# A ring of 24 places in place of 16 for gathered expert results

### What does this kernel compute?

```python
x = x + attn_a(layernorm(x), w_qkv, w_out, q_gain)
x = x + ffn(layernorm(x), router_w, router_bias, wg, wu, wd, swg, swu, swd)
x = x + attn_b(layernorm(x), Wqkv, Wproj, bproj)
x = x + ffn(layernorm(x), router_w, router_bias, wg, wu, wd, swg, swu, swd)

def ffn(...):                      # E = 64 experts of width 64, each token goes to K = 4
    logits = flat @ router_w
    scores = softmax(logits)
    _, topk_idx = top_k(logits + router_bias, K)
    comb = scores of the chosen experts, divided by their sum, 0 elsewhere
    g = silu(einsum('nd,edf->nef', flat, wg)); u = einsum('nd,edf->nef', flat, wu)
    routed = einsum('ne,nef,efd->nd', comb, g * u, wd)
    shared = a gated network of width 512 for every token
    return routed + shared
```

### What does the change do?

The ring gets 24 places, three batches' worth. Places 0 to 11 lie in `spill` and 12 to 15 in `tables` as before, and 16 to 23 in `weights[0]`, the memory of the first attention's weights. There are 12 semaphores in place of 16, one for two neighbouring places (the two tiles of a batch for the same one of the four experts), and VectorE waits once for both gathers.

```diff
-GRING = 2 * TB * K
+GB = 3
+GRING = GB * TB * K
...
-        gring = [spill[:, D * i:D * (i + 1)] for i in range(12)] + [tables[:, D * i:D * (i + 1)] for i in range(GRING - 12)]
+        gring = [spill[:, D * i:D * (i + 1)] for i in range(12)] + [tables[:, D * i:D * (i + 1)] for i in range(4)] + [weights[0][:, D * i:D * (i + 1)] for i in range(8)]
...
-        g_in = [signal(f"g_in{i}", 16 * NT * K // GRING) for i in range(GRING)]
+        g_in = [signal(f"g_in{i}", 16 * TB * len(range(i // K, B, GB))) for i in range(GB * K)]
...
-                                                ).then_inc(g_in[n % GRING].sem, 16)
+                                                ).then_inc(g_in[n % GRING // TB].sem, 16)
...
-                    dve.wait_ge(*g_in[i * TB * K + m](run, 16 * (b // 2 + 1) if isinstance(b, int) else (b - i + 2) * 8))
+                    if tt == 0:
+                        dve.wait_ge(*g_in[i * K + k](run, 16 * TB * (b // GB + 1)))
...
-                        combine(0, b, b % 2, range(0, 6))
+                        combine(0, b, b % GB, range(0, 6))
...
-                        combine(r, b, b % 2)
+                        combine(r, b, b % GB)
```

More of the change, by code:

```diff
@@ L1368, in _ @@
                             late_add(0, EARLY + 1)
-                        combine(0, b, b % 2, range(6, TB * K))
+                        combine(0, b, b % GB, range(6, TB * K))
                         batch_norm(b)
@@ L1676, in _ @@
                     late_gate(r, EARLY + 1, 0)
-                    combine(r, 2, 0)
+                    combine(r, 2, 2)
                     late_gate(r, EARLY + 1, 1)
-                    combine(r, 3, 1)
+                    combine(r, 3, 0)
                     late_add(r, EARLY + 1)
                     for b in range(4, B):
-                        combine(r, b, b % 2)
+                        combine(r, b, b % GB)
                 dve.drain()
```

### What does the profiler show before the change?

One profiled execution on the slowest core, in us unless ns is written; L12 is line 12 of the kernel. 1 busy time (PEld: TensorE's weight loads), 2 busy tenths in 40 slices (PEclk: granted clock), 3 DMA queues, 4 the chain that ended last, 5 costly groups with the idle time before them and its releaser, 6 DMA issues. The chain is left out here.

```text
span 1217.2 us, 23699 instructions
## 1 busy us (share of the span) xinstructions
PE 920.7 (76%) x7450; PEld 692.7 (57%) x7450; DVE 706.3 (58%) x2262; ACT 465.0 (38%) x978; POOL 497.3 (41%) x575
## 2 busy tenths in 40 slices
PE   6987999988625979983586899997658298998430
PEld 5764666677514767862475455576536177786320
DVE  7879888665806334543365889757544633454243
ACT  3653565521000544651365578831101054564000
POOL 2002344364551323317471343448374332332756
PEclk9997999998767999997698799998767688999665
DMA  7496999299723798734259678209121479984434
GB/s 245 82 174 107 257 230 259 73 274 261 199 78 99 229 268 257 252 129 117 70 146 199 118 110 118 37 12 287 52 100 58 128 218 263 270 246 143 122 94 121
DMA packets 159162, 197.86 MB, mean 163 GB/s; under 512 B 17376, under 2 KB 137696, under 8 KB 155872
## 3 DMA queue, kind: packets, MB, share of 16 engines
q1 hardware_dynamic: 105920, 101.96, 36.9%
q0 software_dynamic: 22848, 68.18, 17.7%
q10 hardware_dynamic: 30272, 26.22, 7.2%
HBM read 132.86 MB, written 90.18 MB: 183 GB/s over the span
## 5 line engine op out<-in xcount | busy, mean ns | idle before, releaser
L944 ACT ACTIVATE tmp<-ps 128x256 f32<-128x256 f32 (+1 forms) x344 | 155.6, 477 | 130.7 <-PE ps L891 58.3
L525 POOL DMA_INDIRECT xd<-big,slot x128 | 126.7, 990 | 100.0 <-DVE slot L1511 62.3
L1074 ACT ACTIVATE tmp<-ps 128x384 f32<-128x384 f32 (+1 forms) x256 | 134.8, 543 | 61.8 <-PE ps L696 38.3
L564 POOL DMA_INDIRECT spill<-yd,slot x96 | 97.0, 1011 | 56.2 <-DVE X L1220 27.4
L477 POOL COPY arena<-negmax 24x2048 bf16<-24x2048 bf16 x32 | 60.5, 1890 | 134.2 <-ACT negmax L944 91.2
L605 PE MATMUL ps<-arena 96*128 96x256 bf16 (+1 forms) x512 | 96.9, 275 | 16.9 <-DVE tmp L1289 7.9
L634 PE MATMUL ps<-xt,weights 128*128 128x256 f32 x256 | 70.0, 434 | 45.6 <-issue 24.6
L693 PE MATMUL ps<-arena 120*128 120x256 bf16 (+1 forms) x512 | 100.6, 263 | 0.5 <-ACT tmp L1074 0.2
L1648 DVE SCALAR_TENSOR_TENSOR tmp<-tmp,ps 128x128 f32<-128x128 f32 x128 | 36.8, 287 | 101.4 <-ACT tmp L1143 101.0
L1116 ACT ACTIVATE tmp<-ps 128x512 f32<-128x512 f32 x24 | 14.2, 597 | 212.0 <-remote 120.5
L891 PE MATMUL ps<-ident,big 128*128 128x128 f32 x512 | 73.8, 289 | 21.1 <-DVEq L298 13.0
(11 more groups left out here) (198 smaller groups left out, 1988.6 us busy)
## 6 DMA issues: line engine op xcount, KB each, us to landing
big<-xd POOLq DMA_DIRECT2D x128, 256.0 KB, 4.7
arena<-parts SPq DMA_DIRECT2D x192, 128.0 KB, 5.4
xd<-zero SPq DMA_DIRECT2D x8, 2048.0 KB, 13.8
spill<-in_we SPq DMA_DIRECT2D x128, 128.0 KB, 3.1
yd<-tmp POOLq DMA_DIRECT2D x64, 256.0 KB, 3.1
yd<-tmp ACTq DMA_DIRECT2D x64, 256.0 KB, 3.5
arena<-in_we SPq DMA_DIRECT2D x8, 1024.0 KB
yd<-zero SPq DMA_DIRECT2D x8, 1024.0 KB
```

Source lines behind the costliest of these rows:

```text
L525: pool.indirect_dma_start(xd[:, :], bass.IndirectOffsetOnAxis(ap=slot[:, i, k:k + 1], axis=0), xn_all[:, i, :], None).then_inc(scattered.s ...
L564: pool.indirect_dma_start(gring[n % GRING], None, yd[:, :], bass.IndirectOffsetOnAxis(ap=slot[:, b * TB + m % TB, m // TB:m // TB + 1], ax ...
L944: return act.activation(dst, src, ACT.Copy)
L1074: act.activation(prob[h % 8][:, 0:n], ps[2 + h % 2][:, 0:n], ACT.Exp).then_inc(exp_ready.sem, 1)
```

### How long did it take before?

| | before |
|---|---|
| time, median of 3 runs | 1201.97 us (1198.4 to 1208.67) |
| the profiled execution, span | 1217.2 us |
| TensorE busy | 920.7 us (76%) |
| VectorE busy | 706.3 us (58%) |
| GpSimd busy | 497.3 us (41%) |
| ScalarE busy | 465.0 us (38%) |
| gathers into the ring (line 564) | 128, in two stretches |

### Faster or slower?

The kernel now needs 1.2% more time.

The changed kernel takes 1214.86 us (median of 15 runs, 1209.19 to 1222.17) against 1202.05 us (median of 15, 1195.03 to 1210.1) for the kernel before. The ratio is 1.0118 with a 95% interval of 1.009 to 1.0146: it is slower by 11 to 18 us, and above the range of the prediction.

The account below looks back on a forecast made before the run. VectorE keeps up with GpSimd's gathers unless held, so a deeper ring should recover the last stretch's pause: -7.8, +0.4 and about +1 us sum to -6.4 us, of which -5 us was taken. Predicted 1197 us, range 1189 to 1205.

Parts of the forecast that it names:

- Where a ring matters: In both gather stretches: one gather per 1.25 us, VectorE adds in 0.41 to 0.48 us; depth matters only when VectorE is held.
- The step that failed: Last stretch: eight more places, 10 us of gathers, cover GpSimd's pause at the full ring; -7.8 us, showing in full.
- The middle stretch: VectorE's 14.38 us idle for ScalarE there was counted as 0, because that chain isn't made of gathers.
- The shared semaphore: At the last pair of gathers, the first addition must wait for the second gather: one addition, +0.4 us.
- The further +1 us: At the head of the first stretch, early batches wait for gathers under the shared semaphore: about +1 us.
- The traced execution: Whole kernel: timed run 15 us shorter than profiled, so untraced pauses may be shorter; -5 us taken of the -6.4 us sum.
- The other side: Both pauses: gather traffic holds other engines until the ring fills; middle up to 10 us longer; 1212 us; slower chance 0.08.

Follow-up runs that it names:

- 15 runs: Not a labelled run but a count: 15 timed runs of the changed kernel (24 places, shared semaphores), median 1214.86 us, against the kernel before, 1202.05 us.

### Why was the prediction wrong?

**Main cause.** The deeper ring lets GpSimd issue eight more gathers before it has to stop, and while gathers stream, TensorE's completions reach ScalarE and VectorE late. In the last stretch (from the first gather of the second pass to the last addition) the tanh of ScalarE, for which VectorE waits, began 32.6 us after its matmuls in place of 21.8 us. With the distance that GpSimd may run ahead put back to 16, and the 24 places and shared semaphores kept, the kernel took 1202.29 us (ratio to the kernel before 0.9995, 0.9967 to 1.0024); with 24 ahead, on the same chip, 1216.41 us (1.0112).

**Where a ring matters.** The prediction said that a gather is issued every 1.25 us, that VectorE adds one in 0.41 to 0.48 us, and that the ring matters only where something else holds VectorE. That holds: both pauses that changed are places where VectorE waits for ScalarE.

**The step that failed.** It took the 19.00 us wait of VectorE for ScalarE as given, put eight more gathers (10 us) into GpSimd's 7.8 us of standing there, and counted -7.8 us at the end "in full". The wait was not given. It became 28.75 us, the ring was full again and GpSimd stood 9.15 us, and the last stretch grew from 91.6 to 95.1 us. The cause ran the other way round: the full ring did not merely fall into the pause, it ended it. With 8, 16 and 24 places VectorE's pause was 7.12, 19.00 and 28.75 us, and the tanh began 34.0, 45.1 and 56.1 us after the first gather: 11 us more for each eight gathers, which take 10 us to issue. Where GpSimd was made to stop after 16 gathers until the matmuls had signalled, the tanh came 0.16 us after them and the last stretch fell to 86.5 us.

**The middle stretch.** The prediction counted 0 for it (the stretch from the first gather of the first pass to the end of the projections behind it), since "that chain isn't made of gathers". The wait there was of the same kind. GpSimd stood at the full ring in it already before, for 9.53 us. VectorE's wait for ScalarE was 14.38 us before, 26.87 us after, and 4.71 us with 8 places; counted from the first gather it ended at 55.4, 66.2 and 42.2 us. The stretch went from 133.9 to 140.4 us, 6.5 us of the 10.0 us that the traces show. This was the larger half.

**Why not 20 us.** In both stretches the late completion came about 11 us later, counted from the first gather: the tanh at 56.1 in place of 45.1 us, and in the middle stretch ScalarE's last late wait ended at 64.5 in place of 53.0 us. Yet the stretches grew by 3.5 and 6.5 us. In the last stretch 24 gathers were left behind the pause in place of 32. From the start of that tanh to the end it took 39.0 us (1168.52 to 1207.54) in place of 46.4 us (1166.84 to 1213.29), so 7.4 us came back. In the middle stretch, from the end of ScalarE's last late wait, it took 75.9 in place of 80.9 us, so 5 us came back. Eight gathers are 10 us of issue, so the gathers issued during the pause were work done ahead, as the prediction thought, but paid for with a longer pause.

**The shared semaphore.** The prediction gave the last pair +0.4 us. From the issue of the last gather to the end of the last addition it took 3.42 us before (1209.87 to 1213.29) and 3.80 us after (1203.74 to 1207.54), so +0.38 us. The further +1 us that it gave the early batches is not seen: with 16 places and shared semaphores the middle stretch took 130.7 us, and 133.9 us before. As a whole, sharing costs nothing that can be measured: with 16 places and shared semaphores the ratio was 0.9993 (0.9956 to 1.0029).

**The traced execution.** The prediction took 1.4 us off its sum because the timed run is 15 us shorter than the profiled one. The traced execution of the kernel before was merely a long one: that of the changed kernel has a span of 1211.0 us and lies among its timed ones (1209.19 to 1222.17 us). The timed difference, 12.8 us by the medians, is no smaller than the 10.0 us of the two traces, so nothing speaks for shorter pauses in the timed executions.

**The other side.** The prediction named this outcome as its strongest counter-case: the gathers' own traffic holds the other engines, the stop of the gathers ends the pauses, 1212 us. That was 3 us off the measured 1214.86 us, and what it said of the way there, that the gathers hold the others and that the full ring's stop frees them, is what the runs bear out (that it is their traffic that does it is not shown); that its total came so near is partly luck, as it counted +10 us in the middle stretch and 0 in the last one, where the traces show +6.5 and +3.5 us. It was given a chance of 0.08, and the range ended at 1205 us. What could have raised it was in the rows of before. TensorE's matmuls for the tanh ended at 1145.03 us while ScalarE, idle since 1131.37, began it at 1166.84, and the gathers had stopped at 1161.64. An idle engine whose input was, by its rows, finished 21.8 us earlier is not a pause to be filled; it is one to be explained first.

**What stays open.** Shown is that the delay follows how long the gathers stream: it changed when only the distance ahead did, and it fell to 0.16 us when only a stop was put in. Not shown is what in it does: the work of GpSimd, the descriptors, the transfers or their semaphore updates. The last data packets of the gathers' queue ended at 1163.06 us in the trace of before, 3.8 us ahead of TensorE's update, so at that moment it wasn't simply transfers in flight. Nor is it shown what lets some completions through while the gathers go on: in the kernel that was made to stop once, the next late one came 11.4 us after its matmuls under a stream that did not stop. Nor is it shown whether the matmuls or only their signals were held. The Trainium skill, "SBUF — State Buffer", section "Who interferes with whom", states that a DMA never contends with a compute engine. That section is about the ports of SBUF, and no run here looks at them. The tanh that came 32.6 us after its matmuls under the stream, and 0.16 us after them with the stream stopped, shows that a stream of gathers does hold up TensorE's consumers, by whatever path.

### What carries over to other kernels?

Before a buffer is deepened to cover a pause, ask what ends the pause: if it ends a few microseconds after the producer ran out of places, the producer may be the cause, and more places may lengthen it. To find out, stop the producer once ahead of the pause, or change how far it may run ahead and nothing else. Look for an engine that starts long after the recorded end of its input, with nothing of its own to do. A smaller ring or one well-placed wait can then be worth more than a larger ring: here 8 places gave 0.9889 of the time before, and one wait took 8.6 us off the stretch in which it was put. The two were not run together.

### What did the runs show of the hardware?

TensorE's completions fell behind while GpSimd issued an indirect gather of 128 rows every 1.25 us. In the last stretch of before the first matmul groups were signalled on time (end 1130.73, tanh 1130.77), the group that ended at 1141.58 after 6.3 us (1147.84, with the gathers going on), and the one that ended at 1145.03 after 21.8 us. The completion that the tanh of the last stretch waits for came when the stream stopped, and the longer the stream had been, the later: 3.02, 4.07, 5.20 and 6.25 us after the last issue for 16, 24, 32 and 40 gathers, about 0.13 us more for each gather. The first of these is bounded by the matmuls themselves, which ended at 1136.37 us. Other late completions came through while gathers were still being issued. In the middle stretch of before the transposes of line 615 ended at 562.48 us and their semaphore was updated at 582.47 us, with the gathers running up to 592.8 us. In that of after ScalarE's waits that ended at 565.37 and 586.43 us are of this kind, and so is VectorE's at 1167.80 us in the kernel that was made to stop once. So the stop of the stream is sufficient for the release, but not always needed.
